# A Mamba2 layer with a feed-forward block: two of three chunk states from high and low parts, one slice later

### What does this kernel compute?

```python
proj = hidden_states @ in_proj_w.T
gate, xBC, dt = jnp.split(proj, [INTER, INTER + CONV_DIM], axis=-1)
...
xdt = xc * dtc[..., None]
scores = jnp.einsum('bclhn,bcshn->bchls', Cc, Bc) * Lmat
Ydiag = jnp.einsum('bchls,bcshp->bclhp', scores, xdt)
decay_states = jnp.exp(cs[..., -1:] - cs)
states = jnp.einsum('bclhn,bchl,bclhp->bchpn', Bc, decay_states, xdt)
...
def step(carry, inp):
    st, cd = inp
    new = carry * cd[:, :, None, None] + st
    return (new, carry)
...
Yoff = jnp.einsum('bclhn,bchpn,bchl->bclhp', Cc, prev, jnp.exp(cs))
Y = (Ydiag + Yoff).reshape(Bsz, S, H, P) + x * D[None, None, :, None]
```

### What was edited?

In chunks 0 and 1 the state is made from rounded parts with `products3`; chunk 2 stays fp32. GpSimd makes `xdec` behind its first slice instead of its second, ScalarE copies it to `yT_h` behind its second slice, GpSimd subtracts into `yT_l`. ScalarE's copy of b is split in two, VectorE makes its low part once a unit. The states (TensorE and VectorE) move from behind the fourth slice to behind the fifth, the transposes and what VectorE makes of them from behind the fifth to behind the sixth. `hrow` shares the memory of `sg`.

```diff
+        def in_parts(c):
+            return c < 2
+        def parts_of(t):
+            return t[:, 0:2, :, :].rearrange("p a k n -> p (a k n)")
...
+            def decayed_low(u, c):                                   # GpSimd
+                pool.wait_ge(s_xhi, n_xhi[u, c])
+                pool.tensor_tensor(parts_of(yT_l), xdec[:], parts_of(yT_h).bitcast(fp32), ALU.subtract).then_inc(s_xlo, 1)
...
                     for n, s in enumerate(ring):
                         advance(ahead_of(s))
+                        if n == 0 and v is not None:
+                            decayed(v, c)
                         if n == 1 and v is not None:
-                            decayed(v, c)
+                            decayed_low(v, c)
...
-                act.copy(b_tok[:], m_bank(("btr", u))[:]).then_inc(s_btk, 1)
+                act.copy(b_tok_h[:], m_bank(("btr", u))[:, 0:2 * CHUNK])
+                act.copy(b_tok[:], m_bank(("btr", u))[:, tok(2)]).then_inc(s_btk, 1)
+            def decayed_high(u, c):                                  # ScalarE
+                act.wait_ge(s_xdec, n_xdec[u, c])
+                if c == 0 and u >= 2:
+                    act.wait_ge(s_oh, n_oh[u - 2, NC - 1, 1])
+                if c:
+                    act.wait_ge(s_smm, n_smm[u, 0, 1])
+                act.copy(parts_of(yT_h), xdec[:]).then_inc(s_xhi, 1)
...
             def y_high(w, c, h):
+                if w + 1 < NU and c == 0:
+                    act.wait_ge(s_smm, n_smm[w + 1, 1, 1])
...
+                    if n == 1 and v is not None and in_parts(c):
+                        decayed_high(v, c)
...
+            def low_b(u):                                            # VectorE
+                dve.wait_ge(s_btk, u + 1)
+                if u:
+                    dve.wait_ge(s_smm, n_smm[u - 1, 1, 1])
+                dve.tensor_tensor(b_tok_l[:], m_bank(("btr", u))[:, 0:2 * CHUNK], b_tok_h[:].bitcast(fp32), ALU.subtract).then_inc(s_btl, 1)
...
+                        if seen == 1 and v is not None and c == 0:
+                            low_b(v)
                         if seen == min(4, len(ring)) and v is not None:
                             y_half(v, c, 1)
+                        if seen == min(5, len(ring)) and v is not None:
                             state(v, c)
-                        if seen == min(5, len(ring)) and v is not None:
+                        if seen == min(6, len(ring)) and v is not None:
                             with_dt(v, c + 1)
                             scores(v, c + 1)
...
             def states(u, c):                                        # TensorE
-                pe.wait_ge(s_xdec, n_xdec[u, c])
+                if in_parts(c):
+                    pe.wait_ge(s_xlo, n_xhi[u, c])
+                else:
+                    pe.wait_ge(s_xdec, n_xdec[u, c])
                 if c == 0:
-                    pe.wait_ge(s_btk, u + 1)
+                    pe.wait_ge(s_btl, u + 1)
                 for h in range(2):
+                    half = slice(h * HALF, (h + 1) * HALF)
+                    to = m_bank(("st", u, c, h))[:]
                     m_free(("st", u, c, h))
-                    pe.matmul(m_bank(("st", u, c, h))[:], b_tok[:, tok(c)], xdec[:, h * HALF:(h + 1) * HALF], start=True, stop=True).then_inc(s_smm, 1)
+                    if in_parts(c):
+                        mm = products3(to, (b_tok_h[:, tok(c)], b_tok_l[:, tok(c)]), (parts_of(yT_h)[:, half], parts_of(yT_l)[:, half]), True, True)
+                    else:
+                        mm = pe.matmul(to, b_tok[:], xdec[:, half], start=True, stop=True)
+                    mm.then_inc(s_smm, 1)
...
                         if seen == min(4, len(ring)) and v is not None:
                             y_half(v, c, 1)
+                        if seen == min(5, len(ring)) and v is not None:
                             states(v, c)
-                        if seen == min(5, len(ring)) and v is not None:
+                        if seen == min(6, len(ring)) and v is not None:
                             turn_x(v, c + 1, 0)
                             turn_x(v, c + 1, 1)
```

More of the change, by code:

```diff
@@ L134, in build @@
         c_ch = sb("c_ch", [P, 2, SEQ])
-        b_tok = sb("b_tok", [P, SEQ])
+        b_tok_h = sb("b_tok_h", [P, 2 * CHUNK], f32r)
+        b_tok_l = sb("b_tok_l", [P, 2 * CHUNK], f32r)
+        b_tok = sb("b_tok", [P, CHUNK])
         pm = sb("pm", [P, 2, GH, CHUNK])
@@ L144, in build @@
         ssum = sb("ssum", [P, 2, CHUNK])
-        hrow = sb("hrow", [P, 2, NH])
+        hrow = sg[:, 0, 0:2 * NH].rearrange("p (n h) -> p n h", n=2)
         cpar = sb("cpar", [P, 2, PAR])
@@ L200, in build @@
         n_acc = n_red = table(scan)
+        s_xhi, s_xlo, s_btl = sem("s_xhi"), sem("s_xlo"), sem("s_btl")
         s_xdec, s_rstd, s_ylo, s_half = sem("s_xdec"), sem("s_rstd"), sem("s_ylo"), sem("s_half")
         n_xdec = table((u, c) for u, c in scan if c + 1 < NC)
+        n_xhi = table((u, c) for u in range(NU) for c in range(2))
         NORMS = table(("in", 0, "in", 1, "attn", 0, "mid", 0, "attn", 1, "mid", 1, "fin", 0, "fin", 1)[n:n + 2] for n in range(0, 16, 2))
@@ L1263, in m_free @@
                 elif kind == "btr":
-                    pe.wait_ge(s_btk, key[0] + 1)
+                    pe.wait_ge(s_btl, key[0] + 1)
                 elif kind == "xt":
```

### What did one profiled run look like?

One profiled execution on the slowest core, in us unless ns is written; L12 is line 12 of the kernel. 1 busy time (PEld: TensorE's weight loads), 2 busy tenths in 40 slices (PEclk: granted clock), 3 DMA queues, 4 the chain that ended last, 5 costly groups with the idle time before them and its releaser, 6 DMA issues.

```text
span 1900.8 us, 27978 instructions
## 1 busy us (share of the span) xinstructions
PE 1813.6 (95%) x9906; PEld 1468.1 (77%) x9906; DVE 1374.2 (72%) x2142; ACT 1298.7 (68%) x2525; POOL 787.9 (41%) x611
## 2 busy tenths in 40 slices
PE   6788999999999999999999999999999998899997
PEld 5566888887887888787878787888888876677786
DVE  4578878787778778887788787868787868535323
ACT  4677868686768676867788687867777775334342
POOL 2132534343434343444444343444343424355453
PEclk9899999999999999999999999999999999899999
DMA  3335433343335332534252325232534253133342
GB/s 121 147 97 167 129 114 96 120 139 106 120 113 157 106 120 100 169 101 126 101 166 87 123 83 168 83 134 93 176 93 133 92 167 100 40 88 101 113 131 67
DMA packets 134105, 222.68 MB, mean 117 GB/s; under 512 B 11600, under 2 KB 65616, under 8 KB 125520
## 3 DMA queue, kind: packets, MB, share of 16 engines
q1 hardware_dynamic: 133968, 220.91, 36.6%
HBM read 215.62 MB, written 5.24 MB: 116 GB/s over the span
## 4 chain that ended last, share of the span: by engine, by line
PE 79%; ACT 11%; DVE 4%; issue 3%; POOL 2%; DMA 1%; SPq 0%; DVEq 0%; ACTq 0%; POOLq 0%
PE bank L1274 21%; PE bank L1276 20%; PE bank L1275 20%; PE bank L1331 5%; ACT pm L661 4%; PE bank L1341 4%; PE bank L1313 3%; PE bank L1323 3%; ACT sg L691 1%; POOL yT_l L497 1%; ACT sw_h L592 1%; ACT L647 1%; DMA raw<-w_stream 1%; PE bank L1299 1%; ACT x_ch L642 1%
## 5 line engine op out<-in xcount | busy, mean ns | idle before, releaser
L460 POOL TENSOR_TENSOR sw_l<-raw,sw_h 128x512 fp32r<-128x512 f32 x334 | 434.1, 1305 | 808.2 <-ACT sw_h L592 808.0
L1274 PE MATMUL bank<-xT_h,sw_h 128*128 128x512 f32 x1336 | 547.6, 410 | 7.4 <-DVE x_ch L959 3.9
L1276 PE MATMUL bank<-xT_l,sw_h 128*128 128x512 f32 x1336 | 524.9, 393 | 0.0
L1275 PE MATMUL bank<-xT_h,sw_l 128*128 128x512 f32 x1336 | 523.6, 392 | 0.0
L871 DVE SCALAR_TENSOR_TENSOR x_ch<-bank,cpar,x_ch 128x511 f32<-128x511 f32 (+2 forms) x384 | 287.1, 748 | 114.9 <-ACT x_ch L642 105.9
L661 ACT ACTIVATE pm<-pm,gs 128x128 f32<-128x128 f32 x1024 | 320.1, 393 | 0.0
L1274 PEld LDWEIGHTS bank<-xT_h,sw_h 128*128 128x128 f32 x1336 | 253.5, 190 | 70.2 <-issue 16.6
L1275 PEld LDWEIGHTS bank<-xT_h,sw_l 128*128 128x128 f32 x1336 | 253.7, 190 | 56.8 <-issue 7.5
L1276 PEld LDWEIGHTS bank<-xT_l,sw_h 128*128 128x128 f32 x1336 | 252.8, 189 | 55.1
L1274 PE MATMUL bank<-wo_h,yT_h 128*128 128x512 f32 x600 | 242.0, 403 | 16.7 <-POOL yT_l L497 12.9
L642 ACT ACTIVATE x_ch<-bank,cpar 128x512 f32<-128x512 f32 x128 | 99.1, 774 | 207.0 <-PE bank L1276 206.9
(11 more groups left out here) (111 smaller groups left out, 2532.2 us busy)
## 6 DMA issues: line engine op xcount, KB each, us to landing
raw<-w_stream SPq DMA_DIRECT2D x352, 256.0 KB, 4.7
pm<-css SPq DMA_DIRECT2D x64, 1024.0 KB, 4.8
ebc<-ecs SPq DMA_DIRECT2D x96, 256.0 KB, 4.7
raw<-f_stream SPq DMA_DIRECT2D x91, 256.0 KB, 2.8
acc<-x_in SPq DMA_DIRECT2D x8, 256.0 KB, 5.0
gsd<-acc SPq DMA_DIRECT2D x2, 1024.0 KB, 4.9
gs<-gsd SPq DMA_DIRECT2D x16, 128.0 KB, 4.7
x_ch<-x_in SPq DMA_DIRECT2D x8, 256.0 KB, 5.8
```

Source lines behind the costliest of these rows:

```text
L460: pool.tensor_tensor(sw_l[:, d, :], src, sw_h[:, d, :].bitcast(fp32), ALU.subtract).then_inc(s_lo, 1)
L1274: pe.matmul(to, lh, rh, start=first, stop=False)
L1275: pe.matmul(to, ll, rh, start=False, stop=False)
L1276: return pe.matmul(to, lh, rl, start=False, stop=last)
```

### What were the times without the change?

| what | value |
|---|---|
| runs | 1900.38, 1900.92, 1908.06 us |
| profiled execution | 1902.64 us, span 1900.8 us |
| TensorE (PE) busy | 1813.6 us, 95% |
| VectorE (DVE) busy | 1374.2 us, 72% |
| ScalarE (ACT) busy | 1298.7 us, 68% |
| GpSimd (POOL) busy | 787.9 us, 41% |
| state products L1341 (192 records for 96 products) | 96.0 us busy, 622 ns a record |
| `xdec` on GpSimd, L492, 128x1024 | 1.90 us each, 48 times |
| high part of a slice, ScalarE L592, 128x512 | 0.61 us each |
| low part of a slice, GpSimd L460, 128x512 | 1.31 us each |
| mean granted clock | 0.986 of full |

### What happened to the run time?

The kernel now needs 0.76% more time.

The changed kernel takes 1918.56 us (median of five runs, 1916.66 to 1920.39) against 1903.08 us before (median of five runs, 1900.38 to 1908.06): the ratio is 1.0076, with a 95% interval of 1.0063 to 1.0090. It is slower by 0.76%, some 15 us, where some 0.5% faster had been forecast.

What follows compares the result with a forecast made beforehand. TensorE was taken to bound the first two chunks of a step, busy 95% of the span. From 1900.9 us, 12.5 saved and 2 given back made 1890.4; predicted 1890.5 us, 1885 to 1898 in 8 of 10 cases.

Steps and rivals of the forecast that it cites:

- TensorE saves 0.39 us a chunk: In a step's first two chunks, six rounded passes (1.36 us) replace two fp32 products (1.75 us); 12.5 us over 32 chunks.
- ScalarE, GpSimd and VectorE take the added work in their free time: Added: about 1.1 us ScalarE and 2.6 us GpSimd a chunk, half a microsecond VectorE a unit; ScalarE and GpSimd should absorb theirs.
- the strongest way to a slower kernel: GpSimd delivers the low part late, say 1 us in each of 32 chunks, for 1920 us; any slower result had 0.07.
- The transposes and the scores can move a slice later for nothing: In the first two chunks, transposes move one slice later; scores still have some 4 us before the next chunk's halves.
- the sum: The whole kernel's forecast: 1900.9 us less 12.5 saved plus 2 given back, 1890.4 us.
- The first and the last unit give 2 us back: In these units, with fewer slices, the chain of copy and subtraction stands bare; 2 us added to the time.

### Why was the prediction wrong?

The kernel repeats a step of some 98 us, and in it TensorE takes weight slices of twelve passes (2.73 us each), with the scan's pieces between them. The main cause: the change moves two pieces of VectorE's work behind a weight slice's own work, the state of a chunk behind the fifth slice and the next chunk's xdt and scores behind the sixth, and VectorE then runs late for TensorE. With the changed kernel's work left whole and only these two pieces put ahead of the slice's own work on VectorE, the usual step fell from 98.08 us (100.1 us in every second step, in which VectorE also splits weights of the output projection) to 97.18, and the ratio to the kernel before from 1.0076 (1.0063 to 1.0090) to 0.9977 (0.9954 to 1.0001).

1. *TensorE saves 0.39 us a chunk, 12.5 us in all, as six rounded passes replace two fp32 products.* This held. Six rounded passes took 1.36 us, a chunk was 0.37 us shorter up to the transposes, and where the order took nothing back the step went from 97.92 us before the change to 97.18 us, two times 0.37.

2. *ScalarE, GpSimd and VectorE take the added work in their free time.* This held for GpSimd's low part of the decayed xdt, whose lateness was the strongest way to a slower kernel that I named: TensorE waited for it 3.1 us, in the first and last unit only. That the 1920 us given for that way lie near the measured 1918.56 is chance. With all the added work but every piece at its old place the kernel took 1904.41 us, ratio 0.9998 (0.9984 to 1.0012), so the load does not make it slower than before; but there the low part came late, TensorE waited 9.3 us for it, and nothing was gained.

3. *The transposes and the scores can move a slice later for nothing, as the scores still have some 4 us before TensorE wants them.* This is the step that failed, and it left out the state's move altogether. I measured room in TensorE's time and did not walk VectorE's queue. In the traces VectorE takes its pieces in the order of the program, so a piece waits for whatever the piece ahead of it waits for: xdt and the scores stood behind an idle time of 2.74 us that was not theirs, as the rows below show. The Trainium skill says under "PSUM — Partial Sum Buffer", "Engine vs sequencer instructions" that the queues of VectorE, ScalarE and GpSimd are strict FIFO, and this trace agrees.

   For the scores, the piece ahead is now the sixth slice's gate, whose silu comes on ScalarE behind the exponentials of these same scores and two table loads of 1.28 us each. VectorE's timeline in one step without output weights, the kernel before first and the changed one below (its step begins 9.43 us later):

```profile
873.69 1.28 DVE L906 TENSOR_TENSOR xdt<-bank,gs 128x512 f32<-128x512 f32 x2
874.89 2.35 DVE L916 TENSOR_TENSOR pm<-pm,cb 128x1024 f32<-128x1024 f32 x2
```

```profile
885.39 0.69 DVE L995 TENSOR_TENSOR x_ch<-bank,x_ch 128x512 f32<-128x512 f32 x1 [2.74 <-ACT bank L668]
886.00 1.28 DVE L942 TENSOR_TENSOR xdt<-bank,gs 128x512 f32<-128x512 f32 x2
887.20 3.44 DVE L952 TENSOR_TENSOR pm<-pm,cb 128x1024 f32<-128x1024 f32 x2
```

   VectorE idles 2.74 us for the silu, and the pair of score products takes 3.44 us instead of 2.35. The scores end 890.64 - 859.67 = 30.97 us into the step, 27.00 before: 4.0 us later, though TensorE's transposes moved by only 2.3. That is all of the 4 us of room.

   For the state, the piece ahead is the fifth slice's three taps of the convolution (2.3 us). In a step of the kernel with the scores alone put ahead, VectorE gives the state's bank back 5.0 us after that slice, and TensorE comes for it after 4.5 us. With the change, TensorE's waits for the state rose from 9.1 to 27.5 us. In the kernel before, the state stood ahead of those taps.

4. *What the two moves cost, which the sum has at nothing.* With the state alone put ahead the kernel took 1919.34 us: the late scores made TensorE wait at the sums of squares instead, for 9.6 us. With the scores alone put ahead it took 1916.38 us, and the waits for the state stayed (28.2 us). They don't add up: each late piece alone is enough to lose nearly all. And late scores alone, in the kernel before, made it 1947.27 us, ratio 1.0239 (1.0201 to 1.0277). The two places alone, in the kernel before, with fp32 products and no added work, made it 1914.16 us, ratio 1.0062 (1.0038 to 1.0085).

5. *The first and the last unit give 2 us back, as the copy and the subtraction stand bare there.* Up to the first of the 13 usual steps the changed kernel lost 2.1 us, and behind the last of them it gained 0.45, so it lost 1.6 us in all. The number was near, but in part by luck: with both pieces put ahead TensorE waits for the low part the same 3.1 us there, and the two ends together are 0.5 us shorter than before.

So the sum had the right term for TensorE and zero for the order, which came to about +1 us in a step without output weights (98.08 against 97.18) and +3 us in a step with them. Where the steps with output weights lose more is in the trace: TensorE waits 1.47 us for the first chunk's state there as well, and on VectorE that state stands behind a low part of output weights (0.76 us) besides the taps. That this is the whole reason was not tested. Not settled either is whether the kernel with both pieces put ahead beats the kernel before, as single steps in it ran long.

### What carries over to other kernels?

When a piece of work moves along a bound engine's order, follow the same piece in each other engine's queue, and ask what stands directly ahead of it there and what that waits for; VectorE's busy share of 72% told nothing of it. A consumer that frees a buffer can be put ahead of the slice's own work in its queue even when the producer stands behind that slice. Where two late pieces each close a chain, mending one can show nothing, as here; try both before dropping the idea.

### What did the runs show of the hardware?

A VectorE product of two SBUF operands and a GpSimd subtraction slowed each other where they met. On the changed kernel's timelines of both engines:

```profile
789.49 3.45 DVE L952 TENSOR_TENSOR pm<-pm,cb 128x1024 f32<-128x1024 f32 x2
```

```profile
789.81 2.04 POOL L471 TENSOR_TENSOR sw_l<-raw,sw_h 128x512 fp32r<-128x512 f32 x1 [0.28 <-ACT sw_h L609]
```

Alone, the pair takes 2.35 us and the subtraction 1.30. In the kernel before, in the step read, these products ran while ScalarE was at its exponentials and GpSimd had nothing to subtract; behind the gate they meet GpSimd's next slices. The first of the two products took 1.22 us and the second 2.31. The Trainium skill ("SBUF — State Buffer", "Who interferes with whom") says that a VectorE instruction with two SBUF inputs contends with a GpSimd instruction that reads SBUF, that the lock on their shared ports is exclusive, and that the order of issue decides who blocks. The trace agrees: GpSimd started inside the first product and took 0.74 us longer than alone, and the second product took 1.10 us longer than the first.

A wait of TensorE was followed by a lower clock. In the one step of 102.52 us, of the kernel with state and scores put ahead, VectorE's decay of the state took 2.27 us instead of 1.22 beside a GpSimd subtraction, and then a pair of score products 3.83 instead of 2.35. TensorE stood 2.25 us for the gate behind that pair, and soon after its passes came 0.43 us apart instead of 0.23. Stretches of that trace (us, busy time of each engine, granted clock, DMA share, GB/s):

```profile
606.00:612.00 6.00, 4.42 (x20) 3.34 (x18) 5.96 (x7) 3.49 (x7) 4.36 (x3) 1.00 0.22 77
612.00:615.00 3.00, 2.33 (x8) 1.91 (x9) 1.63 (x4) 1.75 (x4) 2.20 (x2) 0.84 0.01 3
615.00:618.00 3.00, 3.00 (x13) 2.53 (x12) 2.93 (x4) 3.00 (x10) 3.00 (x3) 0.59 0.00 0
618.00:624.00 6.00, 6.00 (x39) 4.90 (x38) 5.36 (x11) 6.00 (x17) 1.65 (x2) 1.00 0.00 0
```

The granted clock was 0.59 over 3 us, for the most part the lower of its two levels, 1.2 of 2.4 GHz, and full again after 618. Not every such wait did this: after a wait of 2.63 us that ended at 1786.50 in the same trace, the clock stayed at 1.00.
